# Cross attention with an expert layer: pair maxima in one reduction, last logits from raw rows, six low weight parts on TensorE and ScalarE

**Profile.** The page is one execution under the profiler, slowest core; times in us unless marked ns, Lnnn a source line. Parts: engine busy times, 40 slices in busy tenths (PEclk is TensorE's granted clock), DMA queues, the critical chain, the costliest instruction groups (busy, mean ns, idle before and its releaser), DMA issues.

```text
span 1580.8 us, 34266 instructions
## 1 busy us (share of the span) xinstructions
PE 1437.5 (91%) x11550; PEld 1125.9 (71%) x11550; DVE 1061.5 (67%) x1437; ACT 846.4 (54%) x1799; POOL 1073.2 (68%) x917
## 2 busy tenths in 40 slices
PE   3889999999999999999999999999999754999997
PEld 3666777776777777777777777777777443989886
DVE  5676767777777777676767777777676578444443
ACT  4455555555555565646465655555655351555554
POOL 3368686867777776777777778676777641676775
PEclk9999999999999999999999999999999775999999
DMA  5444444453536353545353535354535473677875
GB/s 183 127 103 116 133 121 135 119 152 102 169 91 172 100 165 100 157 104 164 99 159 95 159 94 165 100 159 108 158 87 148 124 257 44 120 145 131 144 138 86
DMA packets 134952, 206.74 MB, mean 131 GB/s; under 512 B 33808, under 2 KB 70832, under 8 KB 134656
## 3 DMA queue, kind: packets, MB, share of 16 engines
q1 hardware_dynamic: 120544, 173.20, 40.0%
q0 software_dynamic: 14240, 31.35, 11.1%
HBM read 64.29 MB, written 38.66 MB: 65 GB/s over the span
## 4 chain that ended last, share of the span: by engine, by line
PE 69%; DVE 12%; POOL 9%; issue 6%; ACT 3%; DMA 1%; POOLq 0%; SPq 0%; ACTq 0%; DVEq 0%
PE M L370 11%; PE M L371 10%; PE M L372 10%; PE S L1664 8%; PE O L1680 8%; POOL psum_p L574 7%; DVE mx_other L1146 4%; PE M L1641 4%; DVE mx L1154 2%; PE M L1698 2%; PE M L1896 2%; PE M L1895 2%; ACT pr L858 2%; PE M L1897 2%; PE M L1914 2%
## 5 line engine op out<-in xcount | busy, mean ns | idle before, releaser
L574 POOL TENSOR_TENSOR psum_p<-psum_p,pr 125x896 f32<-125x896 f32 x254 | 536.2, 2111 | 168.9 <-ACT pr L858 148.2
L858 ACT ACTIVATE pr<-S 125x448 f32<-125x448 f32 x768 | 385.3, 540 | 171.3 <-PE S L1664 155.3
L1142 DVE TENSOR_REDUCE mx_first<-M 112x2 f32<-112x1024 f32 x256 | 302.5, 1218 | 99.3 <-PE M L1641 98.7
L1664 PEld LDWEIGHTS S<-qst,kst 128*125 128x125 f32 x1536 | 224.5, 190 | 109.4 <-ACT pr L858 58.2
L1664 PE MATMUL S<-qst,kst 128*125 128x224 f32 x1536 | 286.4, 294 | 13.7 <-ACT pr L858 12.7
L571 POOL TENSOR_TENSOR psum_p<-pr 125x896 f32<-125x896 f32 x64 | 135.1, 2111 | 146.6 <-ACT pr L858 146.6
L1680 PE MATMUL O<-pr,v 125*32 125x224 f32 x3072 | 185.8, 364 | 2.7 <-ACT pr L858 2.7
L1146 DVE TENSOR_REDUCE mx_other<-M 112x4 f32<-112x952 f32 x128 | 141.1, 1144 | 64.3 <-PE M L1641 64.3
L826 ACT ACTIVATE kh_s<-M,bk_s 128x376 fp32r<-128x376 f32 (+1 forms) x128 | 73.7, 576 | 190.3 <-PE M L372 190.3
L370 PE MATMUL M<-ctx_h,wk_h 128*128 128x376 f32 (+1 forms) x384 | 138.6, 361 | 0.9 <-DVE ql_s L1121 0.6
L371 PE MATMUL M<-ctx_l,wk_h 128*128 128x376 f32 (+1 forms) x384 | 132.2, 344 | 0.0
(11 more groups left out here) (242 smaller groups left out, 3082.6 us busy)
## 6 DMA issues: line engine op xcount, KB each, us to landing
kst<-kh_s SPq DMA_DIRECT2D x512, 93.8 KB, 2.4
kst<-kl_s SPq DMA_DIRECT2D x256, 93.8 KB, 2.1
ctx_r<-ctxT SPq DMA_DIRECT2D x48, 375.0 KB, 3.9
qst<-qh_s SPq DMA_DIRECT2D x128, 112.0 KB, 2.9
rows_d<-x_res SPq DMA_DIRECT2D x32, 448.0 KB, 4.3
w_l<-w SPq DMA_DIRECT2D x16, 512.0 KB, 8.0
x_ln<-x SPq DMA_DIRECT2D x17, 448.0 KB, 4.9
q_own<-qh_s SPq DMA_DIRECT2D x256, 28.0 KB, 1.9
```

The lines of the kernel that those rows point to most:

```text
L574: pool.tensor_tensor(out=total, in0=total, in1=tiles[half], op=ALU.add).then_inc(sum_step, 1)
L858: act.activation(pr[0:KP, (3 * g + p) % 2, j, :, :], S[0:KP, n % SB, 0:2 * NQ].rearrange("p (i n) -> p i n", i=2), ACT.Exp).then_inc(exp_d ...
L1142: dve.tensor_reduce(mx_first[0:QP, pair, u:u + 1], M[0:QP, pair, 0:FIRST_KEYS], AX.X, ALU.max).then_inc(max_done, 1)
L1664: last = pe.matmul(S[0:KP, n % SB, NQ * h:NQ * (h + 1)], kst[:, i, j, o:o + KP], qst[:, i, j, :], start=True, stop=True)
```

**Old kernel.**

| what | value |
|---|---|
| median of three runs | 1582.69 us (1578.71 to 1583.12) |
| the profiled execution's own time / its span | 1582.59 us / 1580.8 us |
| TensorE busy, whole span | 1437.5 us (91%) |
| VectorE, ScalarE, GpSimd busy | 1061.5, 846.4, 1073.2 us |
| TensorE busy, 600 to 1240 us | 610.26 of 640 us, granted clock 0.99 |
| TensorE busy, 1262 to 1300 us (last batch's end) | 23.96 of 38 us, granted clock 0.72 |
| TensorE busy, 1300 to 1336 us (routing) | 10.30 of 36 us, granted clock 0.50 |
| TensorE busy, 1336 to 1575 us (experts) | 233.17 of 239 us, granted clock 0.99 |
| VectorE maximum over two halves (L1154), 100 to 1250 us | 61 times, 67.7 us, mean 1110 ns |
| VectorE statistics (L1213), 100 to 1250 us | 28 times, 18.0 us, mean 685 ns |

**Computes.**

```python
def layer(x, ctx):                      # x 16x224x512, ctx 16x750x384, float32
    q, k, v = (norm(x) @ Wq.T + bq, ctx @ Wk.T + bk, ctx @ Wv.T + bv)   # 16 heads of 32
    attn = softmax(q @ k.T * 32 ** -0.5)
    x = x + (attn @ v) @ Wo.T + bo
    y = norm(x)                         # (x - mean) / sqrt(var + 1e-5), no weights
    logits = (y / |y|) @ c_norm.T + y @ w_route.T       # 8 experts
    gates = softmax of the two largest logits, 0 elsewhere
    h = gelu(y @ w1[e] + b1[e])         # 512 -> 256
    return x + sum over e of gates[e] * (h @ w2[e] + b2[e])
```

**Modification.**

- The two half maxima are written side by side into one tile, and `top` takes them together with a reduction over the last axis of two instead of an elementwise maximum of two tiles.
- For the last batch the transposes read the rows before the norm. The logits are computed from them and put right afterwards: the mean times the column sums of the routing weights (`rw_sums`, made once at the start) is taken off, and the two roots scale the rest. Both roots of the last batch come from one chain on a tile of twice the width, 16 steps instead of 27; the norm of the rows runs on ScalarE behind the copies.
- VectorE makes the low parts of pieces 0 to 9 (five of them ahead of the routing, not ten). TensorE makes those of 10 to 15 as identity x raw minus identity x high in PSUM, and ScalarE copies them out: two before the routing sums, four behind. VectorE's second set of one-hot rows waits until all six have been made.
- ScalarE's copies of the transposed rows of the last batch but one stand later in its queue.

The core of the diff:

```diff
+                    scales = rstd2[0:QP, :] if b < B - 1 else late_y[0:QP, 0, :]
...
-                def yT_part(b, i):
-                    if not 0 <= b < B:
+                                       scale=scales[:, qt:qt + 1]).then_inc(yn_done, 1)
+
+                def yT_part(b, i, g=GROUPS):
+                    if not 0 <= b < B or g == GROUPS - 1:
...
+                act.activation(rw_sums[0:QP, :], bank_of("rw", 0)[0:QP, 2 * E * DC:2 * E * (DC + 1)], ACT.Copy)
...
+                def rest_part(k):
+                    act.wait_ge(rest_full, k + 1)
+                    act.activation(pieces[DVE_LOW + k][2], (HP, Y)[k % 2], ACT.Copy).then_inc(rest_out, 1)
...
+                        yT_part(B - 2, 0)
+                        yT_part(B - 2, 1)
...
-                            w_part(n)
-                    if g == GROUPS + NG - 1:
-                        for n in range(ACT_EARLY, W_PIECES):
                             w_part(n)
...
-                    y_apply(b - 1)
+                    if b < B:
+                        y_apply(b - 1)
...
-                    yT_part(b - 1, 1)
+                    yT_part(b - 1, 1, g)
+                    if b == B:
+                        y_apply(b - 1)
...
+                wait_full(act, "O1", B - 1)
+                act.activation(minus_one[:, :], id_s[:, :], ACT.Copy, scale=-1.0).then_inc(masks, 1)
+                for n in range(ACT_EARLY, ACT_EARLY + 2):
+                    w_part(n)
+                rest_part(0)
+                w_part(ACT_EARLY + 2)
                 act.wait_ge(route, GAP_STEP)
                 act.activation(gap[0:QP, :], gap[0:QP, :], ACT.Exp).then_inc(gap_exp, 1)
+                rest_part(1)
+                for n in range(ACT_EARLY + 3, W_PIECES):
+                    w_part(n)
+                for k in range(2, PE_LOW):
+                    rest_part(k)
...
                     if u < QT:
-                        dve.tensor_reduce(mx_first[0:QP, pair, u:u + 1], M[0:QP, pair, 0:FIRST_KEYS], AX.X,
+                        dve.tensor_reduce(mx_parts[0:QP, pair, u, 0:1], M[0:QP, pair, 0:FIRST_KEYS], AX.X,
...
                     both = M[0:QP, pair, 0:QT * OTHER_KEYS].rearrange("p j (q n) -> p j q n", q=QT)
-                    dve.tensor_reduce(mx_other[0:QP, pair, :], both, AX.X, ALU.max).then_inc(max_done, 1)
+                    dve.tensor_reduce(mx_parts[0:QP, pair, :, 1], both, AX.X, ALU.max).then_inc(max_done, 1)
...
-                    dve.tensor_tensor(out=mx[0:QP, :], in0=mx_first[0:QP].rearrange("p j q -> p (j q)"),
-                                      in1=mx_other[0:QP].rearrange("p j q -> p (j q)"), op=ALU.max).then_inc(top_done, 1)
+                    dve.tensor_reduce(mx[0:QP, :], mx_parts[0:QP].rearrange("p j q k -> p (j q) k"), AX.X,
+                                      ALU.max).then_inc(top_done, 1)
...
-                    n, m = roots(b), mv2[0:QP, :, :]
-                    v, y, tmp, off = ve2[0:QP, :], rstd2[0:QP, :], rtmp2[0:QP, :], shift2[0:QP, :]
-                    sq, ln = square[0:QP, :], length[0:QP, :]
+                    n, var = roots(b), mv2[0:QP, :, 1]
+                    v, y, tmp = late_v[0:QP], late_y[0:QP], late_t[0:QP]
                     dve.wait_ge(y_var, QT * (b + 1))
                     dve.wait_ge(yn_done, QT * b)
-                    rsqrt(dve, newton2, n, m[:, :, 1], EPS, ALU.add, v, y, tmp)
-                    n += RSQRT_STEPS
-                    dve.scalar_tensor_tensor(out=off, in0=m[:, :, 0], scalar=-1.0, in1=y, op0=ALU.mult,
-                                             op1=ALU.mult).then_inc(newton2, 1)
-                    wait_free(dve, "lg1", b - 1)
-                    dve.tensor_tensor(out=sq, in0=m[:, :, 1], in1=y, op=ALU.mult).then_inc(newton2, 1)
+                    dve.tensor_scalar(v[:, 0, :], var, EPS, None, ALU.add).then_inc(newton2, 1)
+                    dve.wait_ge(newton2, n + 1)
+                    dve.reciprocal(tmp[:, 0, :], v[:, 0, :]).then_inc(newton2, 1)
                     dve.wait_ge(newton2, n + 2)
-                    dve.scalar_tensor_tensor(out=sq, in0=sq, scalar=float(D), in1=y, op0=ALU.mult,
-                                             op1=ALU.mult).then_inc(newton2, 1)
+                    dve.tensor_tensor(out=tmp[:, 0, :], in0=var, in1=tmp[:, 0, :], op=ALU.mult).then_inc(newton2, 1)
                     dve.wait_ge(newton2, n + 3)
-                    rsqrt(dve, newton2, n + 3, sq, NORM_EPS2, ALU.max, v, ln, tmp)
+                    dve.tensor_scalar(v[:, 1, :], tmp[:, 0, :], float(D), NORM_EPS2, ALU.mult, ALU.max).then_inc(newton2, 1)
+                    rsqrt(dve, newton2, n + 3, None, None, None, v, y, tmp, first=1)
+                    dve.scalar_tensor_tensor(out=shift2[0:QP, :], in0=mv2[0:QP, :, 0], scalar=-1.0, in1=y[:, 0, :],
+                                             op0=ALU.mult, op1=ALU.mult).then_inc(newton2, 1)
+
+                def y_stats_half(b, qt):
+                    if b:
+                        dve.wait_ge(newton2, roots(b))
+                    wait_free(dve, f"O{qt}", b)
+                    dve.bn_stats(stats2[0:QP, qt, :], residual_of(b)[0:QP, qt, :]).then_inc(y_stat, 1)
 
                 def y_stats(b):
...
+                    for qt in range(b == B - 1, QT):
+                        y_stats_half(b, qt)
                     dve.wait_ge(y_stat, QT * (b + 1))
                     dve.tensor_copy(settled[:, :], ones[:, 0:1])
...
+                def last_logits(qt):
+                    wait_full(dve, f"lg{qt}", B - 1)
+                    dve.wait_ge(newton2, roots(B))
+                    n = QT * (B - 1) + 2 * qt
+                    raw, kept = bank_of(f"lg{qt}", B - 1)[0:QP, 0:2 * E], lgs[0:QP, QT * (B - 1) + qt, :]
+                    dve.scalar_tensor_tensor(out=pull[0:QP, :], in0=rw_sums[0:QP, :], scalar=mv2[0:QP, qt, 0:1], in1=raw,
+                                             op0=ALU.mult, op1=ALU.subtract).then_inc(lg_copied, 1)
+                    dve.wait_ge(lg_copied, n + 1)
+                    dve.tensor_scalar(pull[0:QP, :], pull[0:QP, :], late_y[0:QP, 0, qt:qt + 1], -1.0, ALU.mult,
+                                      ALU.mult).then_inc(lg_copied, 1)
+                    dve.wait_ge(lg_copied, n + 2)
+                    dve.scalar_tensor_tensor(out=kept, in0=pull[0:QP, 0:E], scalar=late_y[0:QP, 1, qt:qt + 1],
+                                             in1=pull[0:QP, E:2 * E], op0=ALU.mult, op1=ALU.add
+                                             ).then_inc(freed(f"lg{qt}", B - 1), 1)
+                    wait_free(dve, f"lg{qt}", B - 1)
+
                 def keep_logits(b, qt):
                     if not 0 <= b < B:
+                        return
+                    if b == B - 1:
+                        last_logits(qt)
                         return
...
                     if g == GROUPS:
-                        for n in range(6):
+                        for n in range(4):
                             w_part(n)
...
-                        for n in range(6, 10):
-                            w_part(n)
...
+                    if g == GROUPS + 1:
+                        y_stats_half(B - 1, 0)
+                        w_part(4)
...
+                    if i:
+                        dve.wait_ge(rest_full, PE_LOW)
...
-                for n in range(10, W_PIECES):
+                for n in range(5, DVE_LOW):
...
-                    pe.wait_ge(yn_done, QT * (b + 1))
+                    source = x_res
+                    if b == B - 1:
+                        source = residual_of(b)
+                        wait_free(pe, "O0", b)
+                        wait_free(pe, "O1", b)
+                    else:
+                        pe.wait_ge(yn_done, QT * (b + 1))
                     for c in range(2):
                         for qt in range(QT):
                             o = c * NQ + qt * QP
                             last = pe.transpose(out[:, o:o + QP],
-                                                x_res[0:QP, qt, P * (2 * i + c):P * (2 * i + c + 1)],
+                                                source[0:QP, qt, P * (2 * i + c):P * (2 * i + c + 1)],
...
-                pe.wait_ge(cent_done, 1)
+                pe.wait_ge(cent_done, 2)
+                pe.matmul(out[0:QP, 2 * E * DC:2 * E * (DC + 1)], rw_sum[:, :].broadcast_to([2 * E, QP]), id_s[0:2 * E, 0:2 * E],
...
-                pe.wait_ge(masks, 1)
+                def rest_part(k):
+                    _, hi, lo = pieces[DVE_LOW + k]
+                    banks, out = ((GH - 1, GH), HP) if k % 2 == 0 else ((0, 1), Y)
+                    pe.wait_ge(ew_hi, DVE_LOW + k + 1)
+                    if k >= 2:
+                        pe.wait_ge(rest_out, k - 1)
+                    else:
+                        for bank in banks:
+                            pe.wait_ge(misc_free[bank], USED[bank])
+                    for h in range(2):
```

(54 more changed lines are left out.)

**Estimate beforehand.** The prediction took TensorE's queue to bound the kernel through the attention stage, idling most for the tiny maximum. From 1582.7 us it took 27 for those waits and 4.5 for the tail: 1551 us, between 1543 and 1565.

**After the run.** Faster: a run takes 2.4% less time than it did.

The changed kernel takes 1543.87 us (median of four runs, 1541.60 to 1546.63) against 1582.40 us: a ratio of 0.9762, 95% interval 0.9738 to 0.9785, or 38.5 us less. The profile after is of the slowest of the four runs (1546.63 us, span 1544.8), so its span is only 36.0 us shorter than that of before.

What follows compares the result with a forecast made beforehand.

Steps and rivals of the forecast that it cites:

- the maximum waits for GpSimd, and that one input ends it at some 0.2 us: Attention stage: the maximum over two halves, with two SBUF inputs, waits for GpSimd; a one-input reduction takes some 0.2 us.
- nine tenths of the waits come back, 27 us: Attention stage: of TensorE's 30.6 us of waits on the maximum and logits copies, about nine tenths come back, 27 us.
- routing starts 5.9 us earlier: Tail: with raw rows transposed, the logits come near 1293.6 us and routing from 1294.4 instead of 1300.31, 5.9 us earlier.
- TensorE's two weight parts ahead of the routing sums give 1.4 us of it back: Tail: two parts at 4.8 us each at the low clock, half at the high; of 5.9 us gained, 4.5 kept.
- five weight parts on VectorE behind the table, instead of six, bring the first gathered rows no earlier: Tail, behind the table: one weight part fewer on VectorE frees nothing; the first gathered rows arrive no sooner.
- The way to 1587 us: Strongest way to a longer time: reduction also waits; six low-clock parts delay second one-hot rows about 4 us; slower 0.02.

**Why the prediction was right or wrong.**

The main cause of the 38.5 us is the joined maximum of 112x8 elements. As an elementwise operation on two SBUF tiles it waited for GpSimd's additions (166 to 2083 ns, median 1528), and TensorE's queue waited behind it in 18 places for 26.7 us, and for the logits copies behind it for 3.9 us. As a reduction with one input it takes 154 to 173 ns, and both waits are gone. Put back to two inputs in the changed kernel, it made the kernel 31.4 us longer (1575.23 against 1543.87); alone in the kernel before, the reduction took 32.3 us off (1582.98 to 1550.66).

- That the maximum waits for GpSimd, and that one input ends it at some 0.2 us: right. In the kernel before, all 33 records longer than 0.3 us end 0.02 to 0.03 us behind a GpSimd addition. With GpSimd's additions cut to 8 columns the two-input operation fell to a median of 168 ns by itself.
- That nine tenths of the waits come back, 27 us: this term was mis-sized. I took a tenth off because other waits would take over. They hardly did: all the other waits of TensorE's queue together went from 30.9 to 31.6 us. The medians give 31.4 and 32.3 us, all of the 30.6 us and a little more. In the traces the term is larger still, 35.7 us: from the start of the record ahead to their own start, the 64 transposes of the maxima took 45.8 us before and take 10.1 us now. The some 5 us over the listed waits are an overlap: a transpose that does not wait starts 0.16 us before the record ahead of it ends, and 31 transposes got that back too. The attention stage (first to last transpose of the maxima) agrees: it is 33.6 to 38.4 us shorter when the stretches at the low TensorE clock, which differ from one execution to the next, are taken off (1180.0 and 1181.9 us with two inputs, 1143.5 to 1146.4 with the reduction). These stretches cost 22.9 us in the mean of five profiles with the reduction and 20.5 in the mean of two with two inputs, which is some 2 us of the distance between the traces and the medians.
- That routing starts 5.9 us earlier against the output projection, since the last logits are made from the rows ahead of the norm: right, 21.0 us became 14.9, 6.1 us less.
- That TensorE's two weight parts ahead of the routing sums give 1.4 us of it back: the price of a part was about right (4.8 us estimated and 4.4 measured at the low clock, 2.4 and 2.2 at the high one; the row that it names, scaled by columns alone, would give 3.9), the loss too large. The granted clock rose from 0.50 to 1.00 in the second part, which took 3.0 us. The sums started 1.16 us behind the picks, against 0.15 before, but then ran at the high clock (0.40 and 0.39 us instead of 0.74 and 0.63). So the scan behind the sums came 7.5 us after routing began, against 7.0 before: 0.5 us. From the projection to the first gathered rows the tail became 5.5 us shorter (54.2 to 48.7), where 4.5 were forecast.
- That five weight parts on VectorE behind the table, instead of six, bring the first gathered rows no earlier: right. From the table to the transposes of the first gathered rows it takes 4.84 us, as it did before (4.85).
- The way to 1587 us (the reduction waits as well, and all six parts on TensorE at the low clock hold up the second one-hot rows) had two conditions, and neither came: the reduction does not wait, and only the first part and the start of the second ran at the low clock, so that the last part on TensorE ended at 1281.8 us, 5.1 us ahead of the one-hot rows that wait for it.

The measured 1543.87 us lies inside the range of 1543 to 1565, at its lower edge; two of the four runs (1541.60 and 1542.55) lie below it, so that the median fell inside is partly luck. Of the 7 us below the forecast of 1551, some 4 to 5 are the mis-sized first term and 1 the tail; what is left is about the spread of the runs.

**What to carry to other kernels.**

Here a tiny VectorE operation whose records run from 0.17 to 2.08 us was waiting inside its own record, and the list of VectorE's waits did not show it. Look at minimum and median beside the mean, and at what GpSimd does at the end of the long records. Where GpSimd works all the time, give small joins on the path of TensorE's queue one SBUF input, here by writing both halves into one tile and reducing over them. Work moved onto an engine that idles in a serial tail is worth what it takes from the path: here the logits made from the rows ahead of the norm brought 0.5 us as long as VectorE made all the weight parts, and 5.5 once TensorE and ScalarE made six of them.

**What the runs showed of the hardware that was not expected.**

TensorE's granted clock falls to its low level (0.50 of full speed, 1.2 of 2.4 GHz) inside the attention stage, where the engine is busy 97% of the time (1143.1 of 1173.7 us in the changed kernel). One such place in the changed kernel: TensorE's timeline, and then the busy time and granted clock in windows of 1 us (PE, PEld, DVE, ACT, POOL busy, then the clock, DMA share, GB/s):

```profile
213.04 1.66 PE L1636 MATMUL M<-rw,y_T 128*112 128x16 f32 x16
...
215.06 0.26 PE L1711 MATMUL M<-id_s,mx 112*8 112x112 f32 x1
215.63 0.49 PE L1702 MATMUL M<-kh_s,q_own 32*112 32x512 f32 x4 [0.32 <-issue]
...
216.57 0.41 PE L379 MATMUL M<-xT_h,wq_h 128*128 128x224 f32 x1
```

```profile
215.00:216.00 1.00, 0.68 (x7) 0.27 (x6) 0.52 (x2) 0.65 (x3) 1.00 (x2) 1.00 0.00 0
216.00:217.00 1.00, 1.00 (x10) 0.94 (x6) 0.76 (x1) 0.45 (x2) 1.00 (x2) 0.69 0.09 18
217.00:218.00 1.00, 1.00 (x6) 1.00 (x6) 1.00 (x2) 0.00 (x0) 1.00 (x2) 0.50 0.24 56
218.00:219.00 1.00, 1.00 (x6) 1.00 (x5) 0.60 (x1) 0.19 (x1) 1.00 (x1) 0.50 0.57 135
219.00:220.00 1.00, 1.00 (x6) 1.00 (x5) 0.45 (x1) 0.26 (x1) 0.95 (x1) 0.60 0.59 144
220.00:221.00 1.00, 1.00 (x8) 1.00 (x6) 0.00 (x0) 0.06 (x1) 0.91 (x1) 1.00 0.61 147
```

Ahead of the fall stand 16 matmuls of sixteen columns for the logits, four score products, the transpose of the maxima and 0.32 us of idle time; then the matmuls of 224 columns begin 0.21 us apart, where the last ones at the high clock begin 0.12 us apart. The loss is 0.31 + 0.50 + 0.50 + 0.40 = 1.7 us at one place. In the five profiles with the reduction, stretches that cost 1.5 to 1.7 us come 4 to 13 times in 16 batches; beside them stands one of 5.0 to 6.8 us at the end of the stage in each profile, and one of 3.3 to 3.4 us near 80 us in four of them. Together all stretches cost 17.0 us in one execution of a program and 27.3 in another, and its stage took 1161.8 and 1170.8 us. What sets a stretch off in one batch and not in the next was not tried.
